# Half of the next scores between the two V products, in the pairs behind a burst

**Trace summary.** One profiled execution on the slowest core, in us unless ns is written; L12 is line 12 of the kernel. 1 busy time (PEld: TensorE's weight loads), 2 busy tenths in 40 slices (PEclk: granted clock), 3 DMA queues, 4 the chain that ended last, 5 costly groups with the idle time before them and its releaser, 6 DMA issues.

```text
span 844.4 us, 17756 instructions
## 1 busy us (share of the span) xinstructions
PE 805.7 (95%) x6952; PEld 417.1 (49%) x6952; DVE 675.9 (80%) x1380; ACT 687.4 (81%) x748; POOL 264.1 (31%) x532
## 2 busy tenths in 40 slices
PE   3898999999999999999999999999999999999996
PEld 2533544545455454545545454454545545454453
DVE  6896899968988689986899689996898868973353
ACT  3786888888888888888888888888888888888884
POOL 2223234132532324223341323313253233422321
PEclk9999999999999999999999999999999999999999
DMA  6888646775767738496466874687466973812202
GB/s 220 197 179 156 163 140 162 146 160 144 189 172 125 183 108 213 126 200 114 151 163 175 172 167 139 159 149 165 139 188 167 134 170 112 220 27 50 64 1 38
DMA packets 248306, 123.41 MB, mean 146 GB/s; under 512 B 198376, under 2 KB 215328, under 8 KB 247328
## 3 DMA queue, kind: packets, MB, share of 16 engines
q1 hardware_dynamic: 245744, 121.07, 60.9%
q10 hardware_dynamic: 2480, 1.22, 0.5%
HBM read 81.30 MB, written 40.95 MB: 145 GB/s over the span
## 4 chain that ended last, share of the span: by engine, by line
PE 67%; DVE 13%; ACT 10%; DMA 6%; SPq 2%; issue 1%; DVEq 0%
PE o_ps L579 21%; PE work L600 21%; PE scores L559 12%; PE work L622 11%; ACT probs L472 6%; DMA k_stack<-k_dram 5%; ACT L472 2%; DVE xt_lo L761 2%; SPq L305 1%; ACT gelu L492 1%; DVE o_sb L819 1%; DVE xt_hi L758 1%; SPq L301 1%; DVE w_lo L761 1%; DVE acc L826 1%
## 5 line engine op out<-in xcount | busy, mean ns | idle before, releaser
L472 ACT ACTIVATE probs<-scores 128x1024 f32<-128x1024 f32 x576 | 555.2, 1024 | 110.2 <-PE scores L559 108.2
L464 POOL TENSOR_SCALAR_AFFINE_SELECT probs<-probs 128x256 f32<-128x256 f32 x512 | 258.4, 526 | 557.9 <-ACT probs L472 550.8
L579 PE MATMUL o_ps<-probs,v_ones 128*17 128x512 f32 (+3 forms) x3072 | 277.4, 488 | 3.1 <-DVE o_sb L819 3.1
L559 PE MATMUL scores<-q_stack,k_stack 64*128 64x512 f16 (+3 forms) x1536 | 186.0, 328 | 11.4 <-ACT probs L472 9.8
L579 PEld LDWEIGHTS o_ps<-probs,v_ones 128*17 128x17 f32 x3072 | 74.5, 97 | 141.2 <-issue 130.7
L559 PEld LDWEIGHTS scores<-q_stack,k_stack 64*128 64x128 f16 x1536 | 54.9, 94 | 175.7 <-ACT probs L472 123.3
L819 DVE STREAM_TRANSPOSE o_sb<-o_ps 128x512 f32<-128x512 f32 x64 | 45.6, 713 | 81.1 <-PE o_ps L579 80.5
L600 PE MATMUL work<-xt_hi,w_hi 128*128 128x512 f32 x256 | 106.8, 417 | 3.8 <-DVE gelu L844 2.3
L622 PE MATMUL work<-g_hi,w_hi 64*128 64x512 f32 x512 | 109.5, 424 | 0.0
L622 PE MATMUL work<-g_hi,w_lo 64*128 64x512 f32 x512 | 106.7, 413 | 0.0
L622 PE MATMUL work<-g_lo,w_hi 64*128 64x512 f32 x512 | 105.2, 407 | 0.0
(11 more groups left out here) (69 smaller groups left out, 606.2 us busy)
## 6 DMA issues: line engine op xcount, KB each, us to landing
q_dram<-xt_pair SPq DMA_DIRECT2D x31, 512.0 KB, 4.6
q_stack<-q_dram SPq DMA_DIRECT2D x62, 256.0 KB, 4.1
k_stack<-k_dram SPq DMA_DIRECT2D x124, 128.0 KB, 4.0
w<-w1t SPq DMA_DIRECT2D x8, 1024.0 KB, 7.7
xt_w<-w2t SPq DMA_DIRECT2D x8, 1024.0 KB, 6.7
k_dram<-xt_pair SPq DMA_DIRECT2D x16, 512.0 KB, 3.1
acc<-x SPq DMA_DIRECT2D x32, 256.0 KB, 6.4
out<-acc SPq DMA_DIRECT2D x126, 64.0 KB, 3.2
```

Of the source, the lines that this page charges most:

```text
L464: pool.affine_select(out=blk, in_=blk, compare_op=ALU.is_ge, fill=0.0, base=0, pattern=[[0, 2], [1, P]], channel_multiplier=-1).then_inc(m ...
L472: act.activation(probs[:, slot % RING, 2 * half:2 * half + 2, :].rearrange("p h q -> p (h q)"), scores[:, half, :], ACT.Exp, scale=EXP_SCA ...
L559: last = pe.matmul(scores[:, half, h * BANK + at:h * BANK + at + n], k_stack[rows, g % 2, half, kb * P:(kb + 1) * P], q_stack[rows, g % 2, ...
L579: last = pe.matmul(o_ps[VW * j:VW * j + VC, half, q0 % BANK:q0 % BANK + n], v_ones[:, kb, heads_of(g).start + 2 * j, :], probs[:, slot % R ...
```

**Timings so far.**

| | before |
|---|---|
| time, median of 3 runs | 848.04 us (846.89 to 849.29) |
| the profiled execution | 846.17 us, span 844.4 us |
| granted TensorE clock, mean | 0.996 |
| TensorE busy | 805.7 us, 95% |
| ScalarE busy | 687.4 us, 81% |
| VectorE busy | 675.9 us, 80% |
| GpSimd busy | 264.1 us, 31% |
| chain that ended last | TensorE 67%, VectorE 13%, ScalarE 10%, DMA 6% |

**Reference program.**

```python
def reference(x, W1, b1, W2, b2, scale):
    xn = _layernorm(x, axis=-1)
    # attention: q = k = v = xn in heads
    w = einsum('bhqd,bhkd->bhqk', q, k) / sqrt(hd)
    w = softmax(where(causal, w, mask_value), axis=-1)
    attn = einsum('bhqk,bhkd->bhqd', w, v)
    # FFN: m1, m2 are outer products of sixteen rows of xn
    h = einsum('bsd,hd->bsh', xn, W1) + scale * einsum('bsd,bhd->bsh', xn, m1) + b1
    h = gelu(h, approximate=False)
    ffn = einsum('bsh,oh->bso', h, W2) + scale * einsum('bsh,boh->bso', h, m2) + b2
    return x + attn + ffn
```

**Change tried.** In nine pairs of the first sequence and in four of each later one, TensorE makes the V product of the first slot, one half of the scores of slot + 3, the V product of the second slot, and the other half. The tables of FFN2 passes change too: six passes between instead of four in pairs 3 and 12, eight behind instead of seven, and five in each of the two pairs that follow, instead of seven and six. The number of passes and of matmuls is as it was. The new order of pairs 2 to 8 of the first sequence leaves that sequence's own table (FIRST_BEHIND, not shown) for those pairs as it is.

```diff
@@ -67,25 +67,25 @@
 
 PAIRS = SEQ // 2
 BETWEEN = {
-    3: [("ffn2", 0, 0, 4)],
-    12: [("ffn2", 1, 0, 4)],
+    3: [("ffn2", 0, 0, 6)],
+    12: [("ffn2", 1, 0, 6)],
 }
 BEHIND = {
     0: [("ffn1", 0, 0, 1)],
     1: [("ffn1", 0, 1, 2)],
     2: [("ffn1", 0, 2, MT)],
-    3: [("ffn2", 0, 4, 11)],
-    4: [("ffn2", 0, 11, 18)],
-    5: [("ffn2", 0, 18, 24)],
+    3: [("ffn2", 0, 6, 14)],
+    4: [("ffn2", 0, 14, 19)],
+    5: [("ffn2", 0, 19, 24)],
     6: [("ffn2", 0, 24, 32)],
     7: [("ffn2", 0, 32, 40)],
     8: [("ffn2", 0, 40, 48)],
     9: [("ffn1", 1, 0, 1)],
     10: [("ffn1", 1, 1, 2)],
     11: [("ffn1", 1, 2, MT)],
-    12: [("ffn2", 1, 4, 11)],
-    13: [("ffn2", 1, 11, 18)],
-    14: [("ffn2", 1, 18, 24)],
+    12: [("ffn2", 1, 6, 14)],
+    13: [("ffn2", 1, 14, 19)],
+    14: [("ffn2", 1, 19, 24)],
     15: [("ffn2", 1, 24, 32)],
     16: [("ffn2", 1, 32, 40)],
     17: [("ffn2", 1, 40, 48)],
@@ -105,6 +105,11 @@
     7: [("ffn2", 0, 36, 42)],
     8: [("ffn2", 0, 42, 48)],
 }
+
+
+def apart(b):
+
+    return (4, 5, 13, 14) if b else (2, 3, 4, 5, 6, 7, 8, 13, 14)
 
 
 def bursts(b):
@@ -542,7 +547,7 @@
                     pe.wait_ge(work_free[bank], had)
                 return bank
 
-            def scores_of(slot):
+            def scores_of(slot, halves=(0, 1)):
                 b, g, i = slot // SEQ, slot // NS % GROUPS, slot % NS
                 if slot == 0:
                     pe.wait_ge(first_stacks, 2)
@@ -550,7 +555,7 @@
                     pe.wait_ge(stacks_in[0], 16 * STACK_DMAS)
                 elif i == 0:
                     pe.wait_ge(stacks_in[g % 2], 16 * STACK_DMAS * (2 * b + g // 2 + 1))
-                for half in range(2):
+                for half in halves:
                     if 2 * slot + half >= 2:
                         pe.wait_ge(exp_done, 2 * slot + half - 1)
                     for kb, q0, n, at, _ in columns(i):
@@ -666,12 +671,17 @@
                     end = (b, p) == (B - 1, PAIRS - 1)
                     if slot == 0:
                         pe.wait_ge(first_xt_lo, XT_USES)
-                    if not end:
+                    if p in apart(b):
+                        times_v(slot)
+                        scores_of(slot + 3, (0,))
+                        times_v(slot + 1)
+                        scores_of(slot + 3, (1,))
+                    elif not end:
                         times_v(slot)
                         times_v(slot + 1)
                     for _, *arg in between(b, p):
                         ffn2(b, *arg)
-                    if slot + 3 < ALL:
+                    if p not in apart(b) and slot + 3 < ALL:
                         scores_of(slot + 3)
                     for what, *arg in behind(b, p):
                         if what == "ffn1":
```

**Effect.** Run time stayed within half a per cent, up by 0.34%.

The change made the kernel slower, by 0.3%. Over 20 runs each, the changed kernel took 850.2 us in the median (846.1 to 854.5) and the kernel before 847.2 us (845.0 to 849.3); the ratio is 1.0034, with a 95% interval of 1.0021 to 1.0046. The prediction was 841 us. The changed kernel also varies more: its runs spread over 8.4 us, those of before over 4.3 us.

The account below looks back on a forecast made before the run. TensorE, busy 95% of the span, bounds the kernel. Gains of 0.55 us twice in seven sequences make 7.7 us, the first sequence adds nothing to 1 us, 1 us comes off: 7 us, so 841 us, 8 in 10 between 837 and 846.

Parts of the forecast that it names:

- the waits for ScalarE: Scores on TensorE wait for ScalarE's exponentials, 9.8 us in the trace; overlapping spans make it 1.0 us behind each burst.
- A pair of five FFN2 passes: Walk through a pair in the new order: passes to 4.16 us, exponentials end at 4.27, scores need them at 4.37.
- the extra turn between V and scores: One more turn to V and back on TensorE: 0.22 us in each of two pairs, 0.44 us behind a burst.
- A net gain of 0.55 us in each of fourteen half sequences: Waits removed behind a burst, 1.0 us, less turns of 0.44 us; twice in each of seven sequences, 7.7 us.
- The first sequence, put at nothing to 1 us: Nine changed pairs, where VectorE also holds TensorE up for 3.1 us; gain of nothing to 1 us.
- The rival that was named: Turns cost double in all 37 pairs, 16 us against 14 us of waits removed: 850 us; slower given 0.08.

**Why the prediction was wrong.**

Two words for what follows: a crossing is the stretch from the FFN1 burst in pair 11 to the burst in pair 2 of the next sequence, and an inner half is the rest of a sequence, from the burst in pair 2 to the one in pair 11.

**The cause of the slowdown.** The new order and tables shorten TensorE's work between pair 13 and the end of the sequence. That stretch covers a chain which the change does not shorten: VectorE evacuates the first V product of pair 13 (copies it out of PSUM), splits xt, the transposed input of the next FFN, into a high and a low part, and only then may the 1 MB w2 be loaded into xt's buffer and behind it the next sequence's stacks, the q and k that its scores need. In the kernel before, the stacks landed just in time: three of the seven crossings had waits for them already, of 0.18 to 0.33 us. In the profiled execution after the change TensorE stood 0.8 to 2.2 us at each of the seven crossings, 10.4 us in all. The runs that show it: with the split of xt moved ahead of the evacuation, so that w2 and the stacks behind it are issued earlier (w2 20.4 us after the start of the FFN1 burst and not 23.1), the changed kernel took 838.4 us, not 850.2; the same edit on the kernel before left it at 848.4 us. The crossings fell from a mean of 51.8 us to 49.8, against 50.5 before the change.

**That the waits for ScalarE cost about 1.0 us behind each burst, and that half scores between the V products remove them: right.** The reported waits fell from 9.8 to 1.1 us. A pair of five FFN2 passes, which the prediction had put at 4.16 us without a wait, took 4.22 and had none.

**That the extra turn between V and scores costs 0.22 us in each pair: right.** After the change V takes 0.98 us where its share of the work is 0.86, and the half score ahead of the next V takes 0.32 where 0.21 would do, 0.23 us together. (The trace of before has V at 1.85 us for 1.72 of work, which is 0.13 and not the 0.11 taken; it moves the sum by 0.02 us a pair.) The Trainium skill, in "TensorEngine Tiling (Array Packing)", Key Properties, says that changing the tiling mode drains TensorE. The trace agrees in kind: the V products use 128 rows by 17 columns and the scores 64 rows by 128, and each change between them costs 0.11 to 0.12 us.

**A net gain of 0.55 us in each of fourteen half sequences: right in size, wrong in where it can arrive.** The seven halves that stay inside a sequence gained 0.46 us each in the profiled execution (49.90 to 49.44). With the change behind the first burst alone the kernel took 844.9 us, 2.7 us less than before. With the split of xt moved ahead of the evacuation the kernel gained 9.0 us, somewhat more than the 7 that were forecast. In the profiled execution of that run each of the seven crossings gained 0.69 us (50.48 to 49.79), which held the small waits for the stacks too, and six of the seven inner halves about 0.5 us; the seventh had a wait of 1.1 us for VectorE and took 50.6 us. The first sequence, put at nothing to 1 us, gave nothing that was seen: its stretch from the first burst to pair 11 took 67.4 us with the old order and 67.5 with the new one, in executions whose clock was alike there.

**The step that failed** is the sum "0.55 us, twice in each of seven sequences: 7.7 us". It took every microsecond saved on TensorE as saved at the end, because TensorE was busy 95% of the span. It did not ask, of the half that crosses, what else has to be there when TensorE arrives. The trace of the kernel before had the answer: three waits for the k stack of 0.18, 0.25 and 0.33 us, all at the passage to the next sequence. As a cost they are nothing, but waits at the same place in several sequences say that this load lands just when it is wanted, and that whatever is saved ahead of it turns into waiting. In the second crossing, counted from the first V product of pair 13, TensorE was ready for the new stacks after 18.2 us before and after 17.2 us now (213.21 to 231.38, 216.14 to 233.37), while the stacks came after 18.5 and 19.3 us. The tables have a part in this: three FFN2 passes that stood behind that V product now stand ahead of it, so the chain starts later and has less work over it.

**Why it ended slower and not merely level.** A lost gain would have left the crossings at 50.5 us. In the profiled execution four of the seven, with waits of 0.82 to 1.32 us, were near that: 50.4 to 50.9 us, 0.2 more in the mean. In all seven w2 was issued 0.5 us later against the start of the burst (23.1 us for 22.6). The other three, with waits of 1.90, 2.21 and 2.05 us, took 53.0, 53.5 and 53.3 us and hold 8.4 of the 9.0 us lost. Two things are seen there. The stacks took longer: the last of them landed 11.4 to 11.8 us after the issue of w2, against 10.4 to 10.9 in the other four and 10.7 to 11.1 before the change. Why is not shown. And the granted clock fell, 0.2 to 1.2 us after TensorE had started again, so the same 24 V matmuls took 3.02, 3.60 and 3.31 us instead of 1.92; in the other four the clock stayed.

It shows without traces too: over its 20 runs the changed kernel had a mean granted clock of 0.992, against 0.995 for 25 other runs of the kernel before. Its five shortest runs averaged 0.995 and 847.1 us, its five longest 0.989 and 852.7 us. The Trainium skill says in "TensorE: Matmul & The Clock Gate", Part 1, that the throttled clock is the default and that activity releases it; the trace agrees in so far as the three falls in the crossings came right behind the three longest stops there. The profiled execution was the longest of the twenty, so its crossings lost more than those of a median execution, which ends only 3.0 us behind the kernel before. How many crossings lose the clock in a median execution was not seen.

**The rival that was named was not the one that mattered.** Turns at double the price in all 37 pairs would have made 850 us, which is what came, but by luck: a turn cost 0.23 us and not 0.44. With the pairs behind the second burst put back in every sequence the kernel was faster than before (844.9 us), and with the whole first sequence put back it took almost the same (849.7 us).

**A first repair failed, and showed how tight the crossing is.** With the stacks alone issued ahead of w2, the changed kernel still took 848.9 us and the kernel before took 854.6 us. The w2 load then landed later, VectorE evacuated the last FFN2 result later, and the next sequence's FFN1 waited for its bank, 12.4 us in seven waits in the changed kernel. In the second crossing the first q stack took 4.1 us to land ahead of w2 and 7.0 us behind it, and w2 took 7.4 us behind the stacks and 7.2 ahead of them: exchanging the two loads only exchanges which one is late. The Trainium skill has this in "DMA: Bandwidth & Descriptors", Issuing engines are not separate DMA queues: all DMAs run on the same 16 engines and interleave. The longer landing of whichever load goes second agrees with it.

**Left open.** The new order and the new tables were not run apart behind the second burst, so how the loss splits between less work in the stretch and a later start of the chain is not known. By how much the small extra waits for the evacuation (6.1 us in eight waits, the early split's price) could be had back was not tried.

**What to carry to other kernels.**

Before time is taken out of the busiest engine, look in each stretch for transfers and side engines that already end just as it arrives: the same short wait in the same place of several iterations means no slack, and a saving ahead of it turns into waiting unless the start of that chain moves earlier too. Then find what the chain starts from; putting one of two loads ahead of the other only moved the wait, while starting both earlier gave the whole gain back. A stop of TensorE can cost more than its length, since the clock may fall behind it, as it did in three of the seven crossings.

**What the runs showed of the hardware.**

The price of a stop was uneven. In the changed kernel stops reported as 0.82 to 1.32 us left the granted clock at its full level, while those of 1.90 to 2.21 us were followed by V products that took 1.1 to 1.7 us longer. With the first sequence put back as before, stops of 1.22 to 1.68 us left it, and those of 2.78 and 2.91 us did not.

The length of the stop alone does not settle it. The same wait for VectorE stands near the start of all eight traces, ahead of any instruction that the change moves. Where it lasted 2.25, 2.37 and 2.43 us, no fall of the clock came with it; with 2.38, 2.40, 2.64, 2.68 and 2.69 us one did. In the changed kernel's execution (2.68 us) the clock was then 0.50 from 36 to 42 us, in that of the kernel before (2.25 us) 1.00, and this set the two 2.9 us apart. So a single pair of traces of this kernel can differ by three microseconds ahead of any change, and cutting the span at a repeated event was what separated that from the change.
